# A fused attention and expert layer: four output buffers, rectification on VectorE, and expert matrices staged in DRAM

## The edit

`OU` grows from two to four buffers: the two new ones lie over the first four token tiles of `YR`, which are dead after tile 3, so they serve from tile 6 on. The rectification moves from GpSimd's block building (`bdbuild`) to VectorE's bias addition. `f1` and `f2` are copied once, cast to bfloat16, into DRAM in the layout of the SBUF tiles, by eight transfers on GpSimd's queue in feed-forward rounds 0 to 3; SyncE then loads the blocks, held back by counts of finished selection matmuls.

```diff
@@ buffers
+    f1d = nc.dram_tensor("f1d", [4, 128, NKC, 1024], BF16, kind="Internal").ap()
+    f2d = nc.dram_tensor("f2d", [4, 128, 8, D], BF16, kind="Internal").ap()
...
+    YRF = YR.bitcast(F32)
+    OUX = OU + [YRF[:, 2 * i:2 * i + 2, :].rearrange("p a d -> p (a d)") for i in range(2)]
...
+    def outbuf(tt):
+        return OUX[tt % 2 if tt < 4 else tt % 4]
+
+    def outfree(tt):
+        if tt < 4:
+            return (S[outsem(tt)], 16) if tt >= 2 else None
+        return {0: (S["d_ou0"], 16 * (tt // 4 + 1)), 1: (S["d_ou1"], 16 * (tt // 4 + 1)),
+                2: (S["d_ou2"], 16 * (tt // 4 - 1)), 3: (S["d_ou3"], 16 * (tt // 4 - 1))}[tt % 4]
+
+    def outsem(tt):
+        return "d_ou%d" % (tt % 2 if tt < 4 else tt % 4)
@@ vector_C
-                            ALU.add).then_inc(S["v_inn"], 1)
+                            ALU.add).then_inc(S["v_bia"], 1)
+            e.wait_ge(S["v_bia"], it + 1)
+            e.tensor_scalar(IN[:, blk * 8:(blk + 1) * 8, h4 * 64:(h4 + 1) * 64],
+                            IN[:, blk * 8:(blk + 1) * 8, h4 * 64:(h4 + 1) * 64], 0.0, None,
+                            ALU.max).then_inc(S["v_inn"], 1)
...
-            if half == 0 and tt >= 2:
-                e.wait_ge(S["d_ou%d" % (tt % 2)], 16 * (tt // 2))
-            e.tensor_tensor(OU[tt % 2][:, half * 512:(half + 1) * 512], PK[6 + half][:, :],
+            if half == 0 and outfree(tt) and outfree(tt)[1] > 0:
+                e.wait_ge(*outfree(tt))
+            e.tensor_tensor(outbuf(tt)[:, half * 512:(half + 1) * 512], PK[6 + half][:, :],
@@ gpsimd_B
-                f1load(0)
...
+            if t < 4:
+                f1stage(t)
+                f2stage(t)
...
+        def f1stage(b):
+            e.dma_start(out=f1d[b], in_=dW["f1"].rearrange("(k p) e s f -> p k (e s f)", p=128)
+                        [:, :, b * 1024:(b + 1) * 1024]).then_inc(S["d_fd"], 16)
@@ gpsimd_C
-        f1load(1)
-        for b in range(3):
-            f2load(b)
-            if it == 5:
-                e.wait_ge(S["p_f1"], 32)
-                f1load(2)
...
-                e.tensor_scalar(BD[p % 2][hs(par), :, par * 16:(par + 1) * 16],
-                              IN[hs(par), :, p * 16:(p + 1) * 16], 0.0, None, ALU.max)
+                e.tensor_copy(BD[p % 2][hs(par), :, par * 16:(par + 1) * 16],
+                              IN[hs(par), :, p * 16:(p + 1) * 16])
@@ sync_prog
+            if t == NT - 1:
+                e.wait_ge(S["d_fd"], 16 * 8)
+                e.wait_ge(S["p_w2"], NT * FC)
+                f1load(0)
...
+        f1load(1)
+        e.wait_ge(S["p_sel"], 8)
+        f2load(0)
+        e.wait_ge(S["p_sel"], 24)
+        f2load(1)
+        e.wait_ge(S["p_f1"], 32)
+        f1load(2)
+        e.wait_ge(S["p_sel"], 56)
+        f2load(2)
+        e.wait_ge(S["p_f1"], 64)
+        f1load(3)
+        e.wait_ge(S["p_f1"], 96)
+        f2load(3)
```

More of the change, by code:

```diff
@@ L162, in build_nc @@
     IB = [sbt("IB%d" % i, [128, D], BF16)[:, :] for i in range(12)] + [PREG[:, i * D:(i + 1) * D] for i in range(4)]
-    OU = [sbt("OU%d" % i, [128, D], F32) for i in range(2)]
+    OU = [sbt("OU%d" % i, [128, D], F32)[:, :] for i in range(2)]
     sc.close()
@@ L184, in build_nc @@
         "p_y1t v_y1t p_lg v_lg v_gm v_pm p_pt v_pt "
-        "d_yr d_yr7 d_xu0 d_xu1 d_xv0 d_xv1 d_rx d_f10 d_f11 d_f20 d_f21 d_f22 d_f23 d_ou0 d_ou1 "
-        "g_P p_sel v_sel s_sel p_f1 g_ms g_bh g_bd p_f2 v_ib s_ib d_pm d_px0 d_px1 d_px2 v_inn g_px p_sct v_oz v_cst v_cag g_c1 g_c2 g_crs s_out"
+        "d_yr d_yr7 d_xu0 d_xu1 d_xv0 d_xv1 d_rx d_fd d_f10 d_f11 d_f20 d_f21 d_f22 d_f23 d_ou0 d_ou1 d_ou2 d_ou3 "
+        "g_P v_bia p_sel v_sel s_sel p_f1 g_ms g_bh g_bd p_f2 v_ib s_ib d_pm d_px0 d_px1 d_px2 v_inn g_px p_sct v_oz v_cst v_cag g_c1 g_c2 g_crs s_out"
     ).split()}
@@ L941, in outz @@
                 e.wait_ge(S["v_cag"], tt)
-            e.bn_stats(BS2[:, half, :], OU[tt % 2][:, half * 512:(half + 1) * 512]).then_inc(S["v_cst"], 1)
+            e.bn_stats(BS2[:, half, :], outbuf(tt)[:, half * 512:(half + 1) * 512]).then_inc(S["v_cst"], 1)
             if half == 1:
@@ L1121, in onorm @@
             e.wait_ge(S["g_crs"], tt + 1)
-            e.activation(OU[tt % 2][:, :], OU[tt % 2][:, :], AF.Identity, bias=RS2[tt % 2][:, 1:2],
+            e.activation(outbuf(tt)[:, :], outbuf(tt)[:, :], AF.Identity, bias=RS2[tt % 2][:, 1:2],
                          scale=RS2[tt % 2][:, 0:1]).then_inc(S["s_out"], 1)
@@ L1239, in gpsimd_B, with f2stage @@
         join_A(e)
[L1241 to L1244, removed]
+        def f1stage(b):
+            e.dma_start(out=f1d[b], in_=dW["f1"].rearrange("(k p) e s f -> p k (e s f)", p=128)
+                        [:, :, b * 1024:(b + 1) * 1024]).then_inc(S["d_fd"], 16)
+        def f2stage(b):
+            e.dma_start(out=f2d[b], in_=dW["f2"][4 * b:4 * b + 4, :, :, :].rearrange("e s f d -> (e s) f d")
+                        .rearrange("(j two) f d -> (two f) j d", two=2)).then_inc(S["d_fd"], 16)
         w3v = dW["w3"][0:21 * 128, :].rearrange("(k p) d -> p k d", p=128)
@@ L1328, in bdbuild @@
                     e.wait_ge(S["g_bh"], p + 1)
-                e.tensor_scalar(BD[p % 2][hs(par), :, par * 16:(par + 1) * 16],
-                              IN[hs(par), :, p * 16:(p + 1) * 16], 0.0, None, ALU.max).then_inc(S["g_bd" if par else "g_bh"], 1)
+                e.tensor_copy(BD[p % 2][hs(par), :, par * 16:(par + 1) * 16],
+                              IN[hs(par), :, p * 16:(p + 1) * 16]).then_inc(S["g_bd" if par else "g_bh"], 1)
         def crs(tt):
@@ L1391, in xsload, with f1load, f2load @@
             e.dma_start(out=XSL[n % 2][:, :], in_=xsd[n * 128:(n + 1) * 128, :]).then_inc(S["d_xsl%d" % (n % 2)], 16)
+        def f1load(b):
+            e.dma_start(out=F1[b % 2][:, :, :], in_=f1d[b]).then_inc(S["d_f1%d" % (b % 2)], 16)
+        def f2load(b):
+            e.dma_start(out=F2v[b], in_=f2d[b]).then_inc(S["d_f2%d" % b], 16)
         for n in range(4):
@@ L1437, in sync_prog @@
             e.wait_ge(S["s_out"], tt + 1)
-            e.dma_start(out=dyt[tt * 128:(tt + 1) * 128, :], in_=OU[tt % 2][:, :]).then_inc(S["d_ou%d" % (tt % 2)], 16)
-        for k in range(2):
-            e.wait_ge(S["d_ou%d" % k], 16 * (NS // 2))
+            e.dma_start(out=dyt[tt * 128:(tt + 1) * 128, :], in_=outbuf(tt)[:, :]).then_inc(S[outsem(tt)], 16)
+        for k in range(4):
+            e.wait_ge(S["d_ou%d" % k], 16 * (NS // 4 + (1 if k < 2 else -1)))
     with nc.Block() as block:
```

## What the kernel has to compute

```python
DM, NE, ES, ESZ = (1024, 16, 4, 64)
grouped = x.reshape(x.shape[:-2] + (-1, ne, d))          # groups of 16 tokens
logits = jnp.einsum('...btd,des->...btes', grouped, controller) + tie
perm = (logits == jnp.max(logits, axis=-3, keepdims=True)).astype(x.dtype)
sel = jnp.einsum('...btd,...btes->...besd', grouped, perm)
inner = jax.nn.relu(jnp.einsum('...besd,desf->...besf', sel, f1) + bias)
inter = jnp.einsum('...besf,esfd->...besd', inner, f2)
out = jnp.einsum('...besd,...btes->...btd', inter, perm)
x = _layernorm(x + out)
```

## Baseline

| what | value |
|---|---|
| time, median of 3 runs (lowest to highest) | 2367.89 us (2364.92 to 2378.57) |
| the profiled execution's own time | 2365.85 us |
| its span, slowest core (cores 2347.3 to 2364.3) | 2364.3 us |
| TensorE busy, share of the span | 2049.5 us, 87% |
| VectorE, ScalarE, GpSimd busy | 1179.7, 769.8, 577.9 us |
| selection, first to last matmul in the chain of waits | 1944.2 to about 2098 us |
| output stage, first scatter matmul in the chain of waits | 2116.1 us |
| share of the stores of `y` in that chain, 1900 us to the end | 19.7% |

### Its profile

How to read it: one execution, slowest core, us unless ns; L and a number is a source line. 1 busy time by engine, 2 the same in 40 slices (tenths; PEclk the granted TensorE clock), 3 DMA queues, 4 the chain that set the end, 5 groups by cost and what they waited for, 6 DMA issues and landing times.

```text
span 2364.3 us, 45824 instructions; the slowest of 8 cores (2347.3 to 2364.3 us)
## 1 busy us (share of the span) xinstructions
PE 2049.5 (87%) x15712; PEld 998.3 (42%) x15712; DVE 1179.7 (50%) x2131; ACT 769.8 (33%) x1394; POOL 577.9 (24%) x748
## 2 busy tenths in 40 slices
PE   2489999999899884799999999999999976878776
PEld 1244444444444442344444444444444436742222
DVE  1367777787887773233333333333333233545555
ACT  1365445455454430211111111111020104645554
POOL 4133234234233232000000000000000112446554
PEclk9799999999999987899999999999999978978988
DMA  9812211212211239911010101010101089234443
GB/s 110 108 19 42 41 41 42 45 37 47 46 37 37 50 60 152 161 35 37 20 37 12 44 11 45 11 45 11 45 11 36 13 214 157 43 66 101 101 101 101
DMA packets 98255, 140.16 MB, mean 59 GB/s; under 512 B 10384, under 2 KB 49936, under 8 KB 98032
## 3 DMA queue, kind: packets, MB, share of 16 engines
q0 software_dynamic: 50640, 68.46, 20.1%
q1 hardware_dynamic: 47392, 68.77, 10.3%
HBM read 155.71 MB, written 42.47 MB: 84 GB/s over the span
## 4 chain that ended last, share of the span: by engine, by line
PE 64%; DVE 12%; issue 9%; DMA 9%; ACT 2%; POOL 2%; DVEq 1%; SPq 1%; ACTq 0%; POOLq 0%
PE PK L460 13%; PE PK L490 13%; PE PK L466 13%; PE PK L233 9%; DMA y<-OU 4%; PE PK L531 3%; PE PK L241 3%; DMA XP<-x 3%; DVE AM L715 3%; DVE BF L671 2%; DVE TS L727 2%; PE PK L517 2%; DVE SS L730 2%; PE PK L251 1%; DMA X2L<-x2d 1%
## 5 line engine op out<-in xcount | busy, mean ns | idle before, releaser
L1095 ACT ACTIVATE SL<-PK 128x512 bf16<-128x512 f32 (+1 forms) x176 | 105.1, 597 | 755.8 <-PE PK L460 755.8
L852 DVE TENSOR_TENSOR UB<-SL,PK 128x512 bf16<-128x512 bf16 (+1 forms) x176 | 120.9, 687 | 435.0 <-PE PK L466 435.0
L460 PE MATMUL PK<-H,W 128*128 128x512 bf16 (+1 forms) x1408 | 334.6, 381 | 1.6 <-DVE H L811 1.6
L466 PE MATMUL PK<-H,W 128*128 128x512 bf16 (+1 forms) x1408 | 333.2, 379 | 0.0
L490 PE MATMUL PK<-W,UB 128*128 128x512 bf16 x1408 | 306.6, 379 | 0.0
L466 PEld LDWEIGHTS PK<-H,W 128*128 128x128 bf16 (+1 forms) x1408 | 138.3, 98 | 166.5 <-issue 1.3
L490 PEld LDWEIGHTS PK<-W,UB 128*128 128x128 bf16 x1408 | 136.8, 98 | 165.7 <-issue 3.3
L460 PEld LDWEIGHTS PK<-H,W 128*128 128x128 bf16 (+1 forms) x1408 | 134.5, 98 | 158.3 <-issue 9.7
L1226 POOL TENSOR_TENSOR QT<-QR,EQ 128x512 bf16<-128x512 bf16 x64 | 73.6, 1150 | 515.1 <-ACT EQ L1031 515.1
L233 PE MATMUL PK<-HT,WQ 128*128 128x512 bf16 x512 | 138.2, 419 | 35.7 <-ACT UF L989 34.1
L251 PE MATMUL PK<-WO,OT 128*128 128x512 bf16 x512 | 126.8, 393 | 2.1 <-DVE permreg L752 1.3
(11 more groups left out here) (144 smaller groups left out, 3116.9 us busy)
## 6 DMA issues: line engine op xcount, KB each, us to landing
F<-f POOLq DMA_DIRECT2D x8, 2048.0 KB, 20.1
y<-OU SPq DMA_DIRECT2D x32, 512.0 KB, 4.2
W<-w POOLq DMA_DIRECT2D x10, 1024.0 KB, 48.3
XP<-x POOLq DMA_DIRECT2D x34, 256.0 KB, 4.9
x2d<-permreg SPq DMA_DIRECT2D x32, 256.0 KB, 2.1
xsd<-permreg SPq DMA_DIRECT2D x32, 256.0 KB, 2.4
X2L<-x2d SPq DMA_DIRECT2D x32, 256.0 KB, 3.2
XSL<-xsd SPq DMA_DIRECT2D x32, 256.0 KB, 2.8
```

The lines of the kernel that those rows point to most:

```text
L460: i = e.matmul(PK[2 * (mc % 2)][0:rows, :], W1[:, kc, mc * 128:mc * 128 + rows], H2[t % 2][:, kc, :], start=(kc == 0), stop=(kc == NKC - 1))
L466: i = e.matmul(PK[2 * (mc % 2) + 1][0:rows, :], W2[:, kc, mc * 128:mc * 128 + rows], H2[t % 2][:, kc, :], start=(kc == 0), stop=(kc == NKC ...
L852: e.tensor_tensor(UB[0:rows, mc, :], SL[k % 2][0:rows, :], PK[2 * (mc % 2) + 1][0:rows, :], ALU.mult).then_inc(S["v_u"], 1)
L1095: e.activation(SL[k % 2][0:rows, :], PK[2 * (mc % 2)][0:rows, :], AF.Silu).then_inc(S["s_silu"], 1)
```

## On the chip

Faster: a run takes 2.7% less time than it did.

The changed kernel takes 2304.97 us (median of 4 runs), against 2366.4 us for the kernel before on the same chip (4 runs): a ratio of 0.9729, 95% interval 0.9687 to 0.977. Executions in which one die of the chip showed a lower granted clock and a longer time are left out of the ratios. The profiled execution has a span of 2302.9 us on its slowest core, core 6. The six tests ran beside the kernel before at 2358.6 us (the first four) or 2361.5 us (the last two), so times of tests are read as ratios to it, and stage times from the traces.

The account below looks back on a forecast made before the run. The prediction took TensorE as the limit, held up by store waits in the output rounds and by loads in the selection. It summed 2367.9 - 36 - 8 + 2 = 2326 us, range 2306 to 2346.

Parts of the forecast that it names:

- the wait for stored tiles: Output rounds: four buffers take VectorE's 63.6 us store wait off the path in about 13 of 16 rounds, gaining 36 us.
- the first three rounds would keep their wait: Output stage: the new buffers serve only from tile 6 on, so the first three rounds keep their store wait.
- a round was forecast at 13.0 us: Output stage without store waits: four scatter groups at a mean of 3.25 us make a round, against 15.5 us before.
- half the bytes, later and spread, should give back about 8 us: Selection: lighter, later matrix loads recover about 8 us of the 12.9 us TensorE loses at a DMA share of 0.97.
- one stretch of 40 us (601 matmuls) against the next (887): Selection: TensorE's matmul counts in two successive 40 us stretches, from which a loss of 12.9 us was taken.
- Block building "gets no longer": GpSimd's block building: claimed to take no longer after the change, with no time added to the sum.
- The costs (forecast 2 us): Sixteen VectorE rectifications, 1 us at most on the path, and eight staging copies beside feed-forward rounds, perhaps 1 us.
- The way to a slower kernel: Rival: hand-offs keep output rounds near 15.2 us, staging delays four feed-forward rounds by 4 us each; 2380 us; slower 0.03.

## Looking back

### Why the prediction was right or wrong

The forecast was 2326 us within 2306 to 2346; measured were 2304.97 us, a gain of 61.4 us where 42 were forecast. Direction and places were right; the sizes were too small. Of the 19.4 us that it fell short, 11.1 lie in the selection, 3.3 in the output stage, 3.1 in costs that did not appear (2 us forecast, and the selection began 1.1 us earlier) and 1.0 in the hand-over between the stages; these are means of the cores, and the slowest core gained 0.9 us more.

**The main cause: the wait for stored tiles (forecast 36 us, measured 39.3).** Before, VectorE could not add into an output buffer until the store of the tile two before had landed; it waited 63.6 us for that, and TensorE stood behind it. With four buffers this wait fell to 13.4 us, TensorE's waits for VectorE's evictions from 34.8 to 4.3 us, and the output stage from 245.1 to 205.8 us. With the four buffers alone, on the four cores at undisturbed clock, the stage fell from 246.5 to 207.7 us, against 206.4 in the full change: this part makes nearly all of it. That the first three rounds would keep their wait was right too: from first addition to first addition they gave back 1.5 us, the twelve after them 38.2. The mechanism stood; the term was mis-sized, because a round was forecast at 13.0 us from two neighbouring distances (3.70 and 2.81 us) of a disturbed round. Free rounds take 12.26 us: three quarters of 2.81 us and one of 3.83, in which ScalarE's normalisation delays one eviction. The forecast also had no term for TensorE's clock: after a store wait that left TensorE idle for 7.54 us the granted clock was 0.50, and four scatter matmuls took 1.89 instead of 1.04 us. Without the waits the mean granted clock of the stage rose from 0.907 to 0.979 and TensorE's busy time fell by 12.9 us, a third of what the stage gained.

**The step that failed: "half the bytes, later and spread, should give back about 8 us" (measured 19.1).** The selection fell from 151.9 to 132.8 us. Two things were wrong in this step. The loss was priced by one stretch of 40 us (601 matmuls) against the next (887), as if the next were free; but it holds a wait of 2.30 us for GpSimd's operand, at a granted clock of 0.91 and a DMA share of 0.46, and the changed kernel has a stretch with 954, at 0.96 and 0.27. And the gain was put down to three features together, of which one counts. Spreading the casting loads and lifting GpSimd's hold gave 5 us of selection and no measurable time (ratio 1.0001, 0.998 to 1.0022); issuing the staged blocks at once cost nothing (131.4 us of selection); reading them by GpSimd's queue and not SyncE's kept the gain (132.3 us, 2303.8 us in all). What pays is the staged bfloat16 form: with the blocks issued by the same queue at the same places, the selection took 146.6 us cast from float32 and 132.3 us from the staged copies. On one core 14.68 MB kept the sixteen transfer engines busy for 24.3% of 165 us, where the casting loads took 52.0% at the same places and 56.6% before. Over the whole change, on average of the cores, the 19.1 us are: the idle time of TensorE with no releaser, 25.4 to 18.7 us; the waits for GpSimd's operand, 7.2 to nothing; and the busy time of the same 3,072 matmuls, 116.2 to 110.4 us at a granted clock of 0.907 and 0.944; small waits took 0.6 us more. The forecast had no term for the last two.

In the pauses with no releaser TensorE waits for its own instructions. In the traces of all eight kernels that were run, each pause of over 0.7 us in the selection, 632 of them, ends 0.87 to 1.67 us after a 16 KiB packet on an instruction queue, and they lie whole multiples of 256 TensorE instructions apart. What makes these packets come late is argued, not shown: they pass on the engines that the loads keep busy, and the pauses over 0.7 us come to 23.7 us per core with the casting loads and 13.7 us with the staged ones at the same places, but a packet itself takes 0.98 us (median) before and after the change, so the delay would lie ahead of it. On one core 26 such packets with 0.43 MB pass from 1930 to 2095 us. The Trainium skill ("Runtime: NRT & Kernel Launch", section "Instruction fetch mechanics") says that an engine's sequencer refills its instructions by a transfer queue of its own, in blocks of 16 KiB; the trace agrees in the size, as 0.43 MB in 26 packets is 16.5 KB each. The Trainium skill calls the cost of crossing such a block, in the same section, mostly hidden; in this stage of short matmuls it is not: 15.5 us per core even in the changed kernel.

**A hold that was not seen (7.2 us of waits, worth 3 us).** GpSimd waited for matmuls before it issued three of the loads, and TensorE then waited for the operand that GpSimd builds. The forecast had no term for it. Lifting this hold alone, in the kernel before, took the 7.2 us of waits off every core and shortened the selection from 151.9 to 148.9 us; the idle time without a releaser grew from 25.4 to 29.2 us on average, so more than half of the gain went there. The time of the kernel did not change (ratio 1.0001).

**Block building "gets no longer".** It got shorter, 1493 to 610 ns, because a plain copy replaced the maximum. It mattered little: with the rectification put back on GpSimd the output stage took 207.2 us (205.8 in the change) and the hand-over 18.1 (17.0). GpSimd was never the bound of the rounds.

**The costs (forecast 2 us) did not appear.** The selection starts at 1939.8 us on average, where it started at 1940.9: eight staging copies with casts, in four feed-forward rounds, cost nothing that these traces show. VectorE's sixteen added instructions, 296 ns each, found slack. The way to a slower kernel, rounds held by GpSimd and ScalarE at 15.2 us, did not come about: their busy time fits in 12.26 us.

The Trainium skill ("DMA: Bandwidth & Descriptors", section "Issuing engine by pattern") says that SyncE's or ScalarE's queue is generally faster than GpSimd's. For blocks of 2 MB, spread over the selection, this case shows no difference: 9.6 and 8.9 us to landing from SyncE, 9.6 and 8.8 from GpSimd (medians for `f1` and `f2`).

### What to carry to other kernels

When an engine that others wait for stands until a store has landed, ask how long the slow stores take, not the median: it was 4.2 us here, but the store of the round shown took 12.07 us, and with two buffers the addition had to stand for it. Count back from the next write to see how many buffers are needed, and look for dead memory to hold them. Add to such a wait what TensorE loses after it at the lower clock. Price a busy transfer stage by the share of the transfer engines' time, not by when the loads are issued: the casting loads took 52.0 to 56.6% of it wherever they were put, the copies staged beforehand 24.3%. And take the "free" pace of an engine from a stretch without waits and at full clock, else the gain is underrated.

### What the runs showed of the hardware

- Loads of 2 MB as bfloat16 that are cast from float32 in DRAM land in 20.1 us (14.4 where spread); from a bfloat16 copy in DRAM, contiguous for each partition, in 8.8 to 9.6 us where spread, from either queue, and in 20.3 us where four were issued together.
- In a stage of short matmuls TensorE stops at whole multiples of 256 instructions until about 1.4 us (0.87 to 1.67) after a 16 KiB packet of its instruction queue has landed: 12 pauses of over 0.7 us per core and 22.5 us before, 8.6 and 15.5 us after the change.
- After 7.54 us of idle time TensorE's granted clock was 0.50, the 1.2 GHz level, and four 128x512 matmuls took 1.89 us instead of 1.04.
- On GpSimd a maximum with a constant over 64x512 bfloat16 takes 1493 ns, a copy of the same shape 610 ns; on VectorE the maximum over 128x512 in place takes 296 ns.
- TensorE's idle time with no releaser in the selection goes with the busy share of the transfer engines, though its operands are in SBUF: means of the cores are 24.5 to 29.3 us in the four kernels with casting loads, at a share of 0.60 to 0.62, and 16.8 to 18.7 us in the four with staged ones, at 0.30 to 0.32.
